# A two-layer vision tower in one launch: first loads reordered, filler matmuls, one choice of experts

**Profile.** How to read it: one execution, slowest core, us unless ns; L and a number is a source line. 1 busy time by engine, 2 the same in 40 slices (tenths; PEclk the granted TensorE clock), 3 DMA queues, 4 the chain that set the end, 5 groups by cost and what they waited for, 6 DMA issues and landing times.

```text
span 727.7 us, 20609 instructions
## 1 busy us (share of the span) xinstructions
PE 608.0 (84%) x7912; PEld 549.3 (75%) x7913; DVE 419.1 (58%) x940; ACT 249.4 (34%) x675; POOL 256.0 (35%) x464
## 2 busy tenths in 40 slices
PE   2679899999999999997777876969898517999994
PEld 2569788888888888876666766868888407999994
DVE  2355867776778677757233465647888373433341
ACT  1133544545346445443222403414445201121110
POOL 2111534615435346155131002304322105666752
PEclk9778999999999999999756967959999657999998
DMA  8101011011010110000000162831322101122110
GB/s 304 56 20 37 8 41 39 10 36 46 9 36 13 42 36 9 0 11 11 1 10 10 43 189 62 329 103 57 96 87 66 37 0 30 48 59 59 59 34 14
DMA packets 22505, 39.28 MB, mean 54 GB/s; under 512 B 3360, under 2 KB 18219, under 8 KB 22078
## 3 DMA queue, kind: packets, MB, share of 16 engines
q1 hardware_dynamic: 19006, 29.57, 12.9%
q0 software_dynamic: 3168, 5.48, 2.6%
q10 hardware_dynamic: 288, 3.63, 1.3%
HBM read 27.93 MB, written 11.74 MB: 55 GB/s over the span
## 4 chain that ended last, share of the span: by engine, by line
PE 35%; DVE 21%; issue 16%; POOL 8%; ACT 5%; DVEq 4%; DMA 3%; POOLq 1%; SPq 0%; ACTq 0%
PE ps L813 6%; PE ps L482 4%; PE ps L827 4%; PE ps L393 4%; PE ps L434 3%; PE ps L409 3%; DVEq L1309 2%; DVE col L896 2%; DMA xg<-rel_scratch 2%; DVE xn_b L876 2%; PE ps L454 2%; DVE big L1138 2%; DVE hres L883 2%; PE ps L705 2%; PE ps L562 2%
## 5 line engine op out<-in xcount | busy, mean ns | idle before, releaser
L813 PE MATMUL ps<-kT_all,big 96*128 96x128 f32 (+1 forms) x528 | 65.7, 282 | 1.7 <-DVE big L1292 1.7
L813 PEld LDWEIGHTS ps<-kT_all,big 96*128 96x128 f32 (+1 forms) x528 | 63.0, 197 | 4.0 <-DVE big L1292 4.0
L434 PE MATMUL ps<-tokc,xg 128*108 128x192 f32 x264 | 50.3, 343 | 16.4 <-DVE xg L944 16.4
L1748 POOL TENSOR_TENSOR kblk<-kT_all,head_mask 128x864 f32<-128x864 f32 x11 | 17.9, 1627 | 126.9 <-PE ps L482 119.5
L482 PE MATMUL ps<-kblk,qz 64*108 64x144 f32 x792 | 58.5, 303 | 2.6 <-DVE sc_a L1154 1.4
L1591 ACT ACTIVATE big<-ps 128x384 f32<-128x384 f32 x44 | 21.6, 490 | 111.2 <-PE ps L813 111.2
L434 PEld LDWEIGHTS ps<-tokc,xg 128*108 128x108 f32 x264 | 44.3, 181 | 18.6 <-issue 13.6
L1610 POOL TENSOR_SCALAR col<-col 108x2 f32<-108x2 f32 x44 | 11.7, 265 | 130.1 <-DVE col L869 130.1
L409 PE MATMUL ps<-xnT_b,wc 96*128 96x216 f32 (+1 forms) x220 | 53.5, 386 | 4.5 <-ACT xnT_b L1339 4.5
L466 PE MATMUL ps<-wc,xnT_a 96*36 96x96 f32 (+1 forms) x1056 | 53.3, 261 | 4.4 <-DMA xnT_a<-rel_scratch 4.4
L482 PEld LDWEIGHTS ps<-kblk,qz 64*108 64x108 f32 x792 | 53.1, 182 | 5.0 <-DVE sc_a L1154 1.7
(11 more groups left out here) (207 smaller groups left out, 1339.0 us busy)
## 6 DMA issues: line engine op xcount, KB each, us to landing
x_sb<-x_in SPq DMA_DIRECT2D x22, 324.0 KB, 2.8
big<-moe_in SPq DMA_DIRECT2D x1, 5376.0 KB, 19.0
xg<-rel_scratch SPq DMA_DIRECT2D x22, 182.2 KB
wc<-w_in ACTq DMA_DIRECT2D x1, 2834.0 KB, 9.7
rel_scratch<-big SPq DMA_DIRECT2D x6, 445.5 KB
rel_scratch<-xnT_b SPq DMA_DIRECT2D x11, 162.0 KB, 2.0
xnT_a<-rel_scratch SPq DMA_DIRECT2D x11, 162.0 KB, 2.9
h_rows<-hres SPq DMA_DIRECT2D x11, 162.0 KB
```

The source lines that it names most:

```text
L434: nc.tensor.matmul(bk(u)[0:TT, 0:C], xg[:, u, k * TT:(k + 1) * TT], wt[:, k, :], start=(k == 0), stop=(k == KF - 1))
L813: last = nc.tensor.matmul(bank(u, m // 3)[:, m % 3 * TM:(m % 3 + 1) * TM], w1_now[0:HC + c, u, c, m * 128:(m + 1) * 128], mxT[0:HC + c, u, ...
```

**Starting point.**

| | us |
|---|---|
| median of 3 runs (lowest, highest) | 730.92 (728.94, 735.1) |
| profiled execution, its own time | 729.53 |
| profiled execution, its span | 727.7 |
| TensorE matmul busy | 608.0 (84%) |
| VectorE busy | 419.1 (58%) |
| GpSimd busy | 256.0 (35%) |
| ScalarE busy | 249.4 (34%) |

**Computes.**

```python
h = tok(x)                                   # 64 images, 36 patches of 768 -> rmsnorm, 192 wide, rmsnorm
h = h + attn0(layernorm(h))                  # 12 heads, diagonal masked for patches 1..
h = h + ffn0(layernorm(h))                   # three causal attention experts, gate keeps two of three
h = h + attn1(layernorm(h))                  # 12 heads, relative positions in both directions
h = h + moe(layernorm(h))                    # below

def moe(x):
    scores = einsum('bnc,ce->bne', x, gate_w) + gate_b
    expert = argmax(softmax(scores - gate_center, -1), -1)        # 4 experts, one per token
    h = gelu(einsum('tc,ech->eth', xt, w1) + b1)
    out_all = einsum('eth,ehc->etc', h, w2) + b2
    return out_all[expert of each token]
```

**Change tried.**

- The first pixel tile and the constants that it needs come in transfers of their own, ahead of the rest; the early weights' transfer waits for these constants. The first pair's embedding stands ahead of step(1), and the VectorE work on masks stands behind the first pair's.
- keep_clock(n, count) issues matmuls whose result nobody reads: before the first embedding (13 of another shape), ahead of step(1), in step(1), at nine places of finish(), and ahead of the expert layer.
- The third norm's transposed output gets its own tile xnT_c; its transposes and copies stand ahead of the gate's matmuls.
- In the second loop the values' product moves behind the projection front_v, whose banks change; GpSimd does power(4) ahead of spread_k1.
- The expert weights come in eight parts, one in each pass of the second loop.
- Each pass stores the scores alone; the choice of experts is done once for all 22 tiles.

```diff
-TOK_PACK = [("wt", KF * C), ("g1", KF * NTOK), ("tok_b", C), ("g2", C), ("ident", 128),
-            ("same_image", TT), ("pixel_mean", TT),
+TOK_PACK = [("wt", KF * C), ("g1", KF * NTOK), ("pixel_mean", TT), ("tok_b", C), ("g2", C), ("ident", 128),
+            ("same_image", TT),
...
+TOK_FIRST = TOK_AT["tok_b"][0]
+TOK_USED = TOK_AT["select_image"][0]
...
-        norm_outT = {0: xnT_a, 1: xnT_b, 2: xnT_b, 4: xnT_b}
+        norm_outT = {0: xnT_a, 1: xnT_b, 2: xnT_c, 4: xnT_b}
-        V0, V1 = (2, 3), (0, 1)
+        V0, V1 = (2, 3), (2, 3)
...
 # SyncE
-            sp.dma_start(tokc[:], tok_in).then_inc(sem["tok_consts"], 16)
-            for u in range(2):
-                sp.dma_start(x_sb[:, u, :], x_in[u]).then_inc(load_x[u], 16)
+            sp.dma_start(x_sb[:, 0, :], x_in[0]).then_inc(load_x[0], 16)
+            sp.dma_start(tokc[:, 0:TOK_FIRST], tok_in[:, 0:TOK_FIRST]).then_inc(sem["tok_first"], 16)
+            sp.dma_start(x_sb[:, 1, :], x_in[1]).then_inc(load_x[1], 16)
+            sp.dma_start(tokc[:, TOK_FIRST:TOK_USED], tok_in[:, TOK_FIRST:TOK_USED]).then_inc(sem["tok_consts"], 16)
...
-            sp.dma_start(big[:, 0:BIG_COLS], moe_in).then_inc(sem["moe_weights"], 16)
             with sp.Fori(3, NP) as i:
                 store_rows(i - 3)
                 load_norm(i)
                 load_terms(i)
+                part = bass.ds((i - 3) * MOE_PART, MOE_PART)
+                sp.dma_start(big[:, part], moe_in[:, part]).then_inc(sem["moe_weights"], 16)
...
 # TensorE
+            def keep_clock(n, count):
+                for _ in range(count):
+                    nc.tensor.matmul(bk(n)[:, 0:432], ident, tokw("wt")[:, 0:432], start=True, stop=True)
...
                 if a is not None:
                     transpose_norm(0, a)
+                    if b is None:
+                        keep_clock(3, 1)
...
                     ffn_project(b)
-                    ffn_gate_v(b)
                 if c is not None:
                     transpose_norm(2, c)
+                if b is not None:
+                    ffn_gate_v(b)
...
 # finish(): fillers behind project_out (5), ffn_scores (3), transpose_norm (1), the position projections (2),
 # ffn_turn (1), ffn_values (1), ffn_out (5), transpose_norm (1)
...
+            pe.wait_ge(sem["fills_ready"], 1)
+            for _ in range(13):
+                nc.tensor.matmul(bk(7)[0:TT, 0:TT], ones[:], ones[:], start=True, stop=True)
+            pe.wait_ge(sem["tok_first"], 16)
+            embed(0, 0)
+            embed(0, 1)
             pe.wait_ge(sem["tok_consts"], 16)
+            embed_square(0)
+            keep_clock(7, 5)
             pe.wait_ge(sem["w_consts"], 16)
             pe.wait_ge(sem["ones_ready"], 1)
-            step(0, None, None, None)
             step(1, 0, None, None)
...
                     turn(NP + b, TURN1)
-                    pe.wait_ge(sem["pT_ready"], 3 * (NP + b) + 3)
-                    values(NP + b, 6)
                 if a is not None:
                     pe.wait_ge(sem["load_xnT"], a * 16 + 16)
                     front_v(slab("v1"), V1)
+                if b is not None:
+                    pe.wait_ge(sem["pT_ready"], 3 * (NP + b) + 3)
+                    values(NP + b, 6)
...
+            keep_clock(7, 5)
             turn_x(0, 0)
             turn_x(0, 1)
...
 # VectorE, step(): weigh_pixels(n, 0) moves from behind norm_apply(1, b) to the head
...
-                    choose_expert(c)
...
+            choose_experts()      # the same five operations, once, over 22 tiles
...
 # ScalarE
+            act.wait_ge(sem["fills_ready"], 1)
+            A.activation(y_squares[:, 0, 0:1], ones[0:TT, 0:1], ACT.Square)
+            act.wait_ge(sem["tok_first"], 16)
             act.dma_start(wc[:, 0:early], w_in[:, 0:early]).then_inc(sem["w_consts"], 16)
...
 # GpSimd
             with pool.Fori(1, NP - 3) as i:
+                power(4, i)
                 spread_k1(i + 3)
-                power(4, i)
```

More of the change, by code:

```diff
@@ L58 @@
 SLOT = 100
+MOE_PART = BIG_COLS // (NP - 3)
+assert MOE_PART * (NP - 3) == BIG_COLS
 GROUP = 6
@@ L79, in sb @@
             return ctx.enter_context(nc.sbuf_tensor(name, shape, dtype))
-        names = """tok_consts w_consts w_late side_tables moe_weights load_x0 load_x1 xg_ready ssq_ready tok_ps
+        names = """tok_first tok_consts w_consts w_late side_tables moe_weights load_x0 load_x1 xg_ready ssq_ready tok_ps
             rms1_in rms1 y_ready ysum_ready rms2_ps rms2_in rms2 masks_ready ones_ready fills_ready
@@ L97, in build @@
         sem = {n: ctx.enter_context(nc.semaphore(n)) for n in names}
-        tokc = sb("tokc", [128, TOK_COLS])
+        tokc = sb("tokc", [128, TOK_USED])
         wc = sb("wc", [128, W_COLS])
@@ L132, in build @@
         xnT_b = sb("xnT_b", [HC + 1, 2, 2, TT])
+        xnT_c = sb("xnT_c", [HC + 1, 2, 2, TT])
         sc = sb("sc", [TT, 2 * E0 * TT])
@@ L156, in build @@
         tile_expert = sb("tile_expert", [1, NM], U32)
+        logits, best = (sc[:, n * NT * NE:(n + 1) * NT * NE].rearrange("p (t e) -> p t e", t=NT) for n in range(2))
+        peak = sc[:, 2 * NT * NE:2 * NT * NE + 2 * NT].rearrange("p (n t) -> p n t", n=2)
         mhalf = sb("mhalf", [128, 2])
@@ L315, in save_norm @@
                 plain(sp)
-                sp.dma_start(saved[i], xnT_b[0:HC].rearrange("p u c t -> p (u c t)")).then_inc(sem["xnT_saved"], 16)
+                sp.dma_start(saved[i], xnT_c[0:HC].rearrange("p u c t -> p (u c t)")).then_inc(sem["xnT_saved"], 16)
             for i in range(1, 4):
@@ L638, in step @@
                         pe.wait_ge(sem["biased"], a + 1)
-                    project_heads("q1", "k1", 4, 5, xnT_b, sem["l1_q_ps"], sem["l1_k_ps"])
+                    project_heads("q1", "k1", 4, 5, xnT_c, sem["l1_q_ps"], sem["l1_k_ps"])
             def finish(b, c):
@@ L650, in finish @@
                 project_out(b, slab("o0"), 4)
+                keep_clock(3, 5)
                 transpose_norm(1, b)
@@ L659, in finish @@
                 ffn_scores(b)
+                keep_clock(3, 3)
                 transpose_norm(2, c)
+                keep_clock(3, 1)
                 pe.wait_ge(xnT_s[2], c + 1)
-                project_heads("q1", "k1", 4, 5, xnT_b, sem["l1_q_ps"], sem["l1_k_ps"])
+                project_heads("q1", "k1", 4, 5, xnT_c, sem["l1_q_ps"], sem["l1_k_ps"])
                 pe.wait_ge(sem["f_copied"], b + 1)
@@ L670, in finish @@
                 last.then_inc(sem["relT_ps"], 1)
+                keep_clock(3, 2)
                 pe.wait_ge(sem["l1_q_stored"], b)
@@ L673, in finish @@
                 ffn_turn(b)
+                keep_clock(3, 1)
                 ffn_values(b)
+                keep_clock(3, 1)
                 ffn_out(b)
+                keep_clock(3, 5)
                 transpose_norm(2, b)
+                keep_clock(3, 1)
                 pe.wait_ge(xnT_s[2], b + 1)
-                project_heads("k1", "q1", 5, 4, xnT_b, sem["l1_k_ps"], sem["l1_q_ps"])
+                project_heads("k1", "q1", 5, 4, xnT_c, sem["l1_k_ps"], sem["l1_q_ps"])
+            pe.wait_ge(sem["fills_ready"], 1)
[4 more added lines that the diff above has]
+            embed(0, 1)
             pe.wait_ge(sem["tok_consts"], 16)
+            embed_square(0)
+            keep_clock(7, 5)
             pe.wait_ge(sem["w_consts"], 16)
             pe.wait_ge(sem["ones_ready"], 1)
-            step(0, None, None, None)
             step(1, 0, None, None)
@@ L763, in step1 @@
                     pe.wait_ge(sem["h3"], c + 1)
-                    pe.wait_ge(sem["choice_step"], c * 5)
+                    pe.wait_ge(sem["choice_step"], c)
                 if b is not None:
@@ L779, in _ @@
             step1(None, None, NP - 1)
-            pe.wait_ge(sem["onehot"], NP)
+            pe.wait_ge(sem["onehot"], 1)
             pe.wait_ge(sem["fills_ready"], 2)
@@ L840, in tiles @@
                 answer(p, 1, e1, first)
-            pe.wait_ge(sem["moe_weights"], 16)
+            pe.wait_ge(sem["moe_weights"], 16 * (NP - 3))
+            keep_clock(7, 5)
             turn_x(0, 0)
+            keep_clock(7, 0)
             turn_x(0, 1)
+            keep_clock(7, 0)
             pe.wait_ge(sem["ids_ready"], 2)
@@ L914, in _ @@
             V.memset(xnT_b[HC:HC + 1], 1.0)
+            V.memset(xnT_c[HC:HC + 1], 1.0)
             V.memset(oT[HC:HC + 1], 1.0)
@@ L917, in _ @@
             V.memset(f_oT[HD0:HD0 + 1, :, 1, :], 1.0).then_inc(sem["ones_ready"], 1)
[L918 to L938, removed]
             g1 = tokw("g1").rearrange("p (k n) -> p k n", k=KF).unsqueeze(2).broadcast_to([128, KF, GI, NTOK])
@@ L1043, in step @@
             def step(n, a, b, c, first=False):
+                if n is not None:
+                    weigh_pixels(n, 0)
                 if a is not None:
@@ L1057, in step @@
                     norm_apply(1, b)
-                if n is not None:
-                    weigh_pixels(n, 0)
                 if a is not None:
@@ L1111, in finish @@
```

(73 more changed lines are left out.)

**Effect.** The kernel now needs 3.1% less time.

| | before | after |
|---|---|---|
| median, us (lowest, highest) | 730.88 (728.94, 735.1) | 708.07 (706.5, 711.47) |
| profiled execution, its own time (span) | 729.53 (727.7) | 711.47 (709.6) |
| mean granted TensorE clock | 0.895 | 0.929 |

The ratio after to before is 0.9693, 95% interval [0.9654, 0.9732]: 22.8 us less by the medians.

What follows compares the result with a forecast made beforehand. The prediction took different stages to be bound by different things, TensorE nearly always busy in the two long loops, with savings mostly at the seams. Terms summed to 29 us, less 2 for overrunning fillers, giving 704 us, range 691 to 719.

Steps and rivals of the forecast that it cites:

- Start: Before the first loop: smaller first transfers let matmuls begin near 7 us, not 13.68, saving 5 us; fillers 1 us more.
- First loop: Steady passes of the first loop: the third norm's own buffer and order save 1 us at most, TensorE hardly waiting.
- Tail: End of the first loop: 19 fillers, 7.8 us in all, fit into idle time; 6 of 12 us counted as saved.
- Expert weights: Second loop's transfers: with the 5.4 MB load in parts, terms take about 3 us instead of 11.42, saving 8 us.
- The feared opposite: Second loop: eight weight parts queue ahead of terms and stores, 3 us in each of eight passes; slower kernel given 0.04.
- Second loop: Ten passes: five choice operations leave VectorE, 8.5 us, capped by TensorE's idle time; with the moved values' projection, 6 us saved.
- End: Expert layer: fillers in the wait warm the first expert's matmuls, 4.82 us against 2.68 warm, saving 2 us.

**Why the prediction held in the sum and failed in the second loop.**

The kernel went from 730.88 to 708.07 us (ratio 0.9693, interval 0.9654 to 0.9732); 704 us was predicted, with a range of 691 to 719.

The main cause is TensorE's clock in the tail of the first loop, where the last two pairs drain and the engine waits again and again for a norm that VectorE and GpSimd compute. The 19 filler matmuls stand in these waits: over the last 38 us of the tail the granted clock was 1.00 with them, and over the same work, 53 us long, 0.50 to 0.52 without. With these fillers alone left out the changed kernel took 727.6 us (ratio 0.9912), so by the ratios they are worth about 16 us. The other large terms are the start (with the old one 718.1 us, about 10 us more, of which the traces show 3 to 5 us at the start itself) and the weights in parts (in one transfer 716.7 us, about 5 us more, which is within the noise, but VectorE then waits 6.2 us for the position terms and with the parts not at all). Against them stands the moved values' product (put back alone: 702.7 us, about 8 us less, of which 4.5 us lie in the second loop and the position terms).

Step by step:

- Start. Forecast were 5 us for an earlier first matmul and 1 us for warm matmuls. The first matmul came at 7.21 us in place of 13.68, as said, and the first twelve matmul records took 2.17 us in place of 4.14. The first residual addition was 4.0 us earlier. Part was lost because VectorE now weighs the second pair's pixels first, and that tile was 10.65 us on its way beside the late weights; the prediction priced the masks and the mask load, not this. It held roughly.
- First loop. For the third norm's own buffer 1 us at most was forecast. A steady pass took 29.0 us, before 29.1, which held; the loop as a whole was 1.0 us longer, with a clock of 0.95 in 72 to 108 us where the kernel before had 1.00.
- Tail. The 6 us forecast for the fillers is the term that was most mis-sized. By the time of the kernel they are worth 16 us, and by the traces 14.8 us, since without them the tail takes 84.2 us where the changed kernel takes 69.3. The net gain in the two traces is 6.7 us, because the stretch just ahead of the fillers took 18.4 us at a clock of 0.72 where the kernel before took 12.9 us at 1.00; four other kernels with the same code took 13.7 us there. The price of a filler was also misread: 0.41 us is the share of one record, and a float32 matmul shows as two. Five fillers took 3.79 us, so 19 take about 14 us and not 7.8. They fitted all the same, as TensorE's waits there had been 14.2 us in the kernel before; only the last of them, 0.74 us, lay on the chain, and 0.78 us of the fillers at the start; the prediction had allowed 2 us for that.
- Expert weights, 8 us forecast because the terms that a pass needs waited 11.42 us behind the 5.4 MB load. The second and third steady passes took 33.3 us before and 23.4 after. Only 6.0 us of it comes back with the one transfer, and with it a wait of 10.86 us for the terms, as predicted. The rest goes with the clock, 0.67 before and 0.91 after in the first of these passes; no run parts it from the other edits. The feared opposite, that the parts queue ahead of each pass's terms, did not come: VectorE waited for no terms from the second loop's first residual addition to the sort.
- Second loop. Taking the choice of experts out of the pass was to save 6 us, as "the moved values' projection lets it use it", that is, lets TensorE use VectorE's free time. This is the step that failed. A steady pass went from 10.48 to 10.85 us. Moving the values' product behind the projection did close TensorE's 0.8 us wait for ScalarE's copies, but ScalarE runs in order: it copies that product first and starts the softmax's exponential only then, and it stood 2.05 us for that copy. Nor did the five operations of the choice bring anything: with the values' product and GpSimd's work both in their old order, and the choice gone, five passes took 52.4 us, exactly as before. VectorE spent the free microsecond waiting for GpSimd's power of the norm, which stands behind a spread of the keys of 2.5 us and whose first step took 1.03 us in place of 0.22, as VectorE's centring of the scores now came beside it. And with the power first, the spread falls on the centring, which takes 2.21 us in place of 1.06. Four orders of the values' product and of GpSimd's work gave passes of 10.49, 10.67, 10.85 and 10.85 us. In the changed kernel's trace one of five passes also ran at a lower clock and took 13.78 us; that the longer pass causes this is not shown, since another trace with the same order has no such pass.
- End. Fillers ahead of the first expert were to save 2 us. Its matmuls took 2.84 us in place of 5.02, and the next ones waited 1.11 us for a gather: 1.0 us.

That the sum held is thus partly luck: 27 us was forecast and 22.8 measured, with the 6 us of the second loop missing and the fillers worth more than double their 6 us. The size of single terms stays open within about 4 to 6 us, as code that is the same in two kernels took up to 8 us more or less by its clock.

What the skill states on the clock bears on the main cause. The Trainium skill, "TensorE: Matmul & The Clock Gate", section "What's actually happening", says that the gate has two states, 1.2 and 2.4 GHz, and that "the default state is throttled, and activity releases the throttle". The traces agree: the tail stood at a granted clock of 0.50 to 0.52 without the fillers (1.2 GHz in nearly all of it) and at 1.00 (2.4 GHz) with them, and the first expert's 24 matmul records took 5.02 us in a stretch at 0.55 and 2.84 us at 1.00 behind fillers.

**What to carry to other kernels.**

Where a pipeline drains and TensorE waits some microseconds at a time, look at the granted clock of that stretch first: fillers that fit into the waits cost little (0.74 us on the chain here) and can halve the time of the work between them. Before an operation is taken from a loop, or moved behind another, follow every engine once round the pass in program order; here three chains of nearly the same length lay behind the first, and an engine that runs in order passed the delay on to work whose input was ready, by 1.2 us in the kernel where centring was short. A row that looks like one operation can be two: price a filler from all the records of one call. A large load that can be cut into parts should be, where small transfers on the chain are issued behind it (10.86 us for one of them here).

**What the runs showed of the hardware.**

VectorE's subtraction of two tensors in SBUF (108x864) took 1.06 us alone, 1.26 us where the last 0.35 us of GpSimd's spread ran beside its start, and 2.21 us where the last 1.30 us did. VectorE's reduction of one such tensor took 1.05 us in every pass, beside the spread or not. It works the other way too: GpSimd's addition on 108x2 took 0.22 us, and 1.03 us where it began during the subtraction. The Trainium skill, "GPSIMD Engine Reference", section "Key points", says that GpSimd shares its SBUF interfaces with VectorE, with contention for VectorE instructions that have two SBUF inputs; the traces agree, and the price here was 1.15 us on the subtraction, when an order on GpSimd changed that looked free.

The clock of an untouched stretch differs from one execution to the next: in 72 to 108 us it was 0.86 in three of the kernels with the new start and 0.95 in three others, and the mark at 313.95 us moved between 311 and 322 us with it.
